# Down products of three tiles moved to another PSUM bank, three filler groups dropped, and the order of calls on all engines changed

**Trace summary.** One profiled execution on the slowest core, in us unless ns is written; L12 is line 12 of the kernel. 1 busy time (PEld: TensorE's weight loads), 2 busy tenths in 40 slices (PEclk: granted clock), 3 DMA queues, 4 the chain that ended last, 5 costly groups with the idle time before them and its releaser, 6 DMA issues.

```text
span 124.3 us, 3209 instructions; the slowest of 8 cores (122.4 to 124.3 us)
## 1 busy us (share of the span) xinstructions
PE 115.2 (93%) x1330; PEld 92.2 (74%) x1330; DVE 83.1 (67%) x155; ACT 77.3 (62%) x129; POOL 40.2 (32%) x52
## 2 busy tenths in 40 slices
PE   6989999999999999969997999899998999979981
PEld 1848899989899888858886978697684584738360
DVE  2387784149971599617976879437968936794661
ACT  4017968725597985799866597787676544850200
POOL 2000000773879515429745603780001511000000
PEclk9999999988888999999999999999999999999999
DMA  4689999999000069400000000000000020202002
GB/s 47 183 259 285 270 300 369 332 305 312 34 13 11 3 175 341 167 11 5 0 0 5 5 0 0 0 5 0 0 5 0 0 84 8 84 0 84 3 0 84
DMA packets 5870, 11.78 MB, mean 95 GB/s; under 512 B 672, under 2 KB 1056, under 8 KB 5856
## 3 DMA queue, kind: packets, MB, share of 16 engines
q1 hardware_dynamic: 5728, 11.45, 29.8%
q0 software_dynamic: 128, 0.13, 0.3%
HBM read 10.53 MB, written 1.05 MB: 93 GB/s over the span
## 4 chain that ended last, share of the span: by engine, by line
PE 61%; DMA 13%; ACT 9%; DVE 7%; issue 4%; SPq 3%; DVEq 0%; ACTq 0%
PE bank L419 23%; PE bank L580 13%; DMA hid<-downT 7%; DMA s<-wqT 6%; PE bank L560 6%; PE bank L538 3%; PE bank L605 3%; PE bank L480 3%; ACT u L869 2%; PE bank L506 2%; PE bank L393 2%; PE bank L489 2%; PE bank L628 1%; SPq L327 1%; PE bank L374 1%
## 5 line engine op out<-in xcount | busy, mean ns | idle before, releaser
L580 PE MATMUL bank<-had_signs,u_hi 128*128 128x512 f32 x32 | 13.2, 412 | 0.5 <-DVE u_lo L1132 0.4
L1360 POOL TENSOR_TENSOR s<-s,srow 128x512 f32<-128x512 f32 x8 | 8.4, 1046 | 14.9 <-DVE srow L1075 14.8
L580 PE MATMUL bank<-had_signs,u_lo 128*128 128x512 f32 x32 | 12.6, 395 | 0.0
L1347 POOL TENSOR_TENSOR wv_lo<-v_kd,wv_hi 128x1024 fp32r<-128x1024 f32 x2 | 4.7, 2382 | 19.6 <-ACT wv_hi L748 19.6
L1053 DVE SCALAR_TENSOR_TENSOR s<-bank,cst_sb 128x512 f32<-128x512 f32 x8 | 5.2, 687 | 8.5 <-PE bank L480 8.5
L289 POOL TENSOR_TENSOR gT<-gT 128x256 f32<-128x256 f32 x12 | 8.5, 734 | 5.6 <-ACT gT L807 5.3
L1386 POOL TENSOR_SCALAR sc<-sc,wsum 128x1 f32<-128x1 f32 x4 | 1.1, 264 | 26.0 <-DVE sc L1155 26.0
L419 PE MATMUL bank<-h_hi,wq_hi 128*128 128x256 f32 x32 | 9.3, 292 | 0.0
L560 PE MATMUL bank<-q1T,up_w 128*128 128x128 bf16 x128 | 8.2, 219 | 1.1 <-issue 0.9
L419 PE MATMUL bank<-h_hi,wq_lo 128*128 128x256 f32 x32 | 9.2, 286 | 0.0
L419 PE MATMUL bank<-h_lo,wq_hi 128*128 128x256 f32 x32 | 9.2, 286 | 0.0
(11 more groups left out here) (143 smaller groups left out, 341.8 us busy)
## 6 DMA issues: line engine op xcount, KB each, us to landing
x_in<-x SPq DMA_DIRECT2D x4, 256.0 KB, 6.8
k_bd<-wkT SPq DMA_DIRECT2D x4, 256.0 KB, 6.1
s<-wqT SPq DMA_DIRECT2D x4, 256.0 KB, 7.8
v_kd<-wvT SPq DMA_DIRECT2D x1, 1024.0 KB, 11.5
late<-upT SPq DMA_DIRECT2D x1, 1024.0 KB, 15.9
hid<-upT SPq DMA_DIRECT2D x1, 1024.0 KB, 17.9
late<-downT SPq DMA_DIRECT2D x1, 1024.0 KB, 8.2
hid<-downT SPq DMA_DIRECT2D x1, 1024.0 KB, 8.4
```

Source lines behind the costliest of these rows:

```text
L580: mm = pe.matmul(dst, piece[:, 4 * half + m, :], block_signs[m], start=(m == 0 and piece is u_hi), stop=(m == 3 and piece is u_lo))
L1347: pool.tensor_tensor(part(w_lo["wv"], *k), staged("wv", *k), part(w_hi["wv"], *k).bitcast(F32), ALU.subtract).then_inc(p_wvlo, 1)
L1360: pool.tensor_tensor(s[:, c % 2, heads(r), :], s[:, c % 2, heads(r), :], srow[:, 2, heads(r)].unsqueeze(2).broadcast_to([P, 8, T]), ALU.mu ...
```

**Timings so far.**

| what | value |
|---|---|
| three runs, us | 125.25, 124.55, 126.86; median 125.25 |
| profiled execution, us | 126.08, with a span of 124.3 on its slowest core |
| TensorE busy | 115.2 us, 93% of the span |
| VectorE / ScalarE / GpSimd busy | 83.1 / 77.3 / 40.2 us |
| mean granted TensorE clock of the eight cores | 0.974 to 0.992 |

**Computes.**

```python
def hbitlinear(x, w, bits):
    xq = act_quant(fwht(x), bits)          # Hadamard transform, then 8-bit quantization per token
    wq = weight_quant(w)                   # ternary weights
    return jnp.einsum('bsd,fd->bsf', xq, wq)
...
x = x + attn(cond(x, itok_B_0_7, w1, bias), Wq, Wk, Wv, Wo)         # 16 heads of 32, causal, ALiBi
x = x + ffn(cond2(x, itok_B_1_198, w2), w_up, w_down)               # hbitlinear 512->1024, relu^2, hbitlinear 1024->512
```

**Patch.**

`down` of tiles 0 to 2 writes bank 6 in place of bank 3, and `add_out` reads it there; `hadamard1` keeps bank 3. The waits that the shared bank needed change with it. Three `fill_c` groups (3, 5 and 3 matmuls) are dropped, the group ahead of the last tile's second transpose goes from 13 to 7, and fillers write bank 7. The call lists of TensorE, ScalarE, VectorE and GpSimd are reordered throughout; the later part of TensorE's and parts of VectorE's and ScalarE's are shown.

```diff
             def fill_c(c, n):
                 pe.wait_ge(a_g, c + 1)
-                keep_clock(n, up_w[:, 0, :], bank[6])
+                keep_clock(n, up_w[:, 0, :], bank[7])
...
                 if f == 0:
                     pe.wait_ge(a_qk, 2 * JOBS)
-                elif f < LAST:
+                else:
                     pe.wait_ge(a_y1, f)
-                else:
-                    pe.wait_ge(d_out, f - 2)
...
                 pe.wait_ge(a_q2t, f + 1)
                 if f == 0:
                     pe.wait_ge(d_fready, 4)
-
-                if f + 2 < NPAIR:
-                    pe.wait_ge(a_y1, f + 3)
+                    pe.wait_ge(a_g, NPAIR)
                 else:
                     pe.wait_ge(d_out, f)
                 for k in range(FC):
-                    mm = pe.matmul(bank[3], q2T[:, k, :], down_w[:, k, :], start=(k == 0), stop=(k == FC - 1))
+                    mm = pe.matmul(bank[6], q2T[:, k, :], down_w[:, k, :], start=(k == 0), stop=(k == FC - 1))
...
 # TensorE
             scores(1)
             pv(0)
             v_product(1)
-            v_product(2)
-            turn_p(1, 0)
             o_product(0)
             qk(15)
+            cond2(0)
+            turn_p(1, 0)
             turn_p(1, 1)
-            cond2(0)
-            w_total(1)
+            v_product(2)
             scores(2)
             pv(1)
+            w_total(1)
+            hadamard1(0)
             v_product(3)
-            hadamard1(0)
             o_product(1)
...
             up(1, 1)
-            hadamard1(2)
             o_product(3)
             turn_q1(2)
+            cond2(3)
+            up(2, 0)
+            turn_q2(0)
+            up(2, 1)
+            hadamard1(3)
             hadamard2(1, 0)
-            up(2, 0)
-            cond2(3)
-            up(2, 1)
             hadamard2(1, 1)
-            turn_q2(0)
-            fill_c(3, 3)
+            turn_q1(3)
             down(0)
-            hadamard2(2, 0)
-            turn_q2(1)
-            hadamard1(3)
-            hadamard2(2, 1)
-            fill_c(3, 5)
-            turn_q1(3)
-            down(1)
             up(3, 0)
             up(3, 1)
+            hadamard2(2, 0)
+            hadamard2(2, 1)
+            turn_q2(1)
+            hadamard2(3, 0)
+            down(1)
             turn_q2(2)
-            fill_c(3, 3)
+            hadamard2(3, 1)
             down(2)
-            hadamard2(3, 0)
-            hadamard2(3, 1)
-            keep_clock(13, up_w[:, 0, :], bank[6])
+            keep_clock(7, up_w[:, 0, :], bank[7])
             last_turn_q2(1)
             last_turn_q2(0)
             fill_c(3, 2)
...
 # ScalarE
             copy_pt(1, 0)
-            w_abs_sum(1, 0)
-            w_abs_sum(1, 1)
-            copy_qk(15)
             copy_pt(1, 1)
             copy_g(0)
+            copy_qk(15)
+            w_abs_sum(1, 1)
+            copy_v(2)
+            copy_o(1)
             w_round(1, 0)
...
 # VectorE
-                dve.scalar_tensor_tensor(out_sb[:, f % 2, :], bank[3], sc2[:, f % 2, 5:6], x_in[:, f, :], ALU.mult, ALU.add).then_inc(d_out, 1)
+                dve.scalar_tensor_tensor(out_sb[:, f % 2, :], bank[6], sc2[:, f % 2, 5:6], x_in[:, f, :], ALU.mult, ALU.add).then_inc(d_out, 1)
...
             add_x(3)
             farthest_stage(1, 1)
-            clip(1, 1)
             round2(0)
+            turn_g(3)
+            lo_u(1, 0)
+            max1(3)
             lo_u(1, 1)
-            turn_g(3)
+            scale1(3)
             farthest_stage(2, 0)
+            farthest_stage(2, 1)
+            round1(3)
+            lo_u(2, 0)
             max2(1)
...
             lo_u(3, 0)
+            max2(2)
+            scale2(2)
             lo_u(3, 1)
-            add_out(2)
+            round2(2)
             last_max2(0)
+            add_out(1)
             last_max2(1)
             scale2(3)
+            add_out(2)
             last_round2()
```

More of the change, by code:

```diff
@@ L656, in _ @@
             qk(4)
+            qk(5)
             cond1(2)
             cond1(3)
-            qk(5)
             qk(6)
@@ L665, in _ @@
             qk(10)
-            v_product(0)
-            turn_p(0, 0)
             qk(11)
@@ L670, in _ @@
             qk(13)
+            v_product(0)
+            w_total(0)
+            turn_p(0, 0)
             turn_p(0, 1)
-            w_total(0)
             qk(14)
@@ L690, in _ @@
             turn_p(2, 1)
+            cond2(1)
             turn_q1(0)
-            cond2(1)
             scores(3)
+            up(0, 0)
             pv(2)
-            up(0, 0)
             up(0, 1)
@@ L699, in _ @@
             hadamard2(0, 0)
+            cond2(2)
+            turn_p(3, 0)
+            turn_p(3, 1)
             hadamard2(0, 1)
-            turn_p(3, 0)
-            cond2(2)
+            pv(3)
             turn_q1(1)
-            turn_p(3, 1)
+            hadamard1(2)
             up(1, 0)
-            pv(3)
             up(1, 1)
-            hadamard1(2)
             o_product(3)
             turn_q1(2)
+            cond2(3)
[3 more added lines that the diff above has]
+            hadamard1(3)
             hadamard2(1, 0)
-            up(2, 0)
-            cond2(3)
-            up(2, 1)
             hadamard2(1, 1)
-            turn_q2(0)
-            fill_c(3, 3)
+            turn_q1(3)
             down(0)
-            hadamard2(2, 0)
-            turn_q2(1)
-            hadamard1(3)
-            hadamard2(2, 1)
-            fill_c(3, 5)
-            turn_q1(3)
-            down(1)
             up(3, 0)
             up(3, 1)
+            hadamard2(2, 0)
[3 more added lines that the diff above has]
+            down(1)
             turn_q2(2)
-            fill_c(3, 3)
+            hadamard2(3, 1)
             down(2)
-            hadamard2(3, 0)
-            hadamard2(3, 1)
-            keep_clock(13, up_w[:, 0, :], bank[6])
+            keep_clock(7, up_w[:, 0, :], bank[7])
             last_turn_q2(1)
@@ L879, in _ @@
             copy_qk(0)
-            split_columns("wq", 0)
             split_columns("wk", 3)
             copy_qk(1)
+            split_columns("wq", 0)
+            copy_qk(2)
             split_columns("wq", 1)
-            copy_qk(2)
+            copy_qk(3)
+            copy_qk(4)
             split_columns("wq", 2)
-            copy_qk(3)
+            split_columns("wq", 3)
             copy_hi(2)
-            copy_qk(4)
-            split_columns("wq", 3)
             copy_hi(3)
             copy_qk(5)
+            copy_qk(6)
             split_w("wv", 0)
-            copy_qk(6)
-            split_w("wv", 1)
             copy_qk(7)
             copy_qk(8)
+            copy_qk(9)
+            split_w("wv", 1)
+            copy_qk(10)
             exp(0, 0)
-            copy_qk(9)
-            copy_qk(10)
+            copy_qk(11)
+            copy_qk(12)
             exp(0, 1)
+            copy_qk(13)
+            split_wo()
+            copy_pt(0, 0)
+            copy_pt(0, 1)
             copy_v(0)
[L902 to L906, removed]
             w_round(0, 0)
-            copy_qk(13)
+            copy_o(0)
             copy_qk(14)
             w_round(0, 1)
-            copy_o(0)
             exp(1, 0)
+            exp(1, 1)
             copy_v(1)
-            exp(1, 1)
+            w_abs_sum(1, 0)
             copy_pt(1, 0)
-            w_abs_sum(1, 0)
-            w_abs_sum(1, 1)
-            copy_qk(15)
             copy_pt(1, 1)
             copy_g(0)
+            copy_qk(15)
+            w_abs_sum(1, 1)
+            copy_v(2)
+            copy_o(1)
             w_round(1, 0)
-            copy_o(1)
-            copy_v(2)
             exp(2, 0)
@@ L931, in _ @@
             copy_q1t(0)
-            copy_o(2)
             relu(0, 0)
             square(0, 0)
+            copy_o(2)
             relu(0, 1)
@@ L939, in _ @@
             exp(3, 1)
+            w_round(1, 1)
             split_u(0, 1)
-            w_round(1, 1)
+            copy_g(2)
+            copy_pt(3, 0)
+            copy_pt(3, 1)
             scale_y1(1)
             copy_hid()
-            copy_g(2)
+            copy_o(3)
             copy_q1t(1)
-            copy_pt(3, 0)
-            copy_pt(3, 1)
             relu(1, 0)
-            copy_o(3)
             square(1, 0)
             relu(1, 1)
+            scale_y1(2)
             square(1, 1)
-            scale_y1(2)
-            split_u(1, 0)
             scale_y2(0)
             copy_q1t(2)
+            split_u(1, 0)
+            copy_g(3)
+            relu(2, 0)
             split_u(1, 1)
-            relu(2, 0)
-            copy_g(3)
+            copy_q2t(0)
+            relu(2, 1)
             square(2, 0)
-            relu(2, 1)
             square(2, 1)
-            copy_q2t(0)
+            scale_y1(3)
             split_u(2, 0)
+            copy_q1t(3)
+            split_u(2, 1)
             scale_y2(1)
[L966 to L970, removed]
             relu(3, 0)
             square(3, 0)
+            split_u(3, 0)
+            copy_q2t(1)
+            split_u(3, 1)
```

(92 more changed lines are left out.)

**Outcome.** Change in run time: -4.2%.

The changed kernel took 120.05 us (median of 4 runs, 119.16 to 120.30), where the kernel before, run beside it, took 125.50 (4 runs, 124.55 to 126.86). The ratio is 0.958, with a 95% interval of 0.949 to 0.966. The profiled execution took 120.07 us, and its span is 118.3.

The account below looks back on a forecast made before the run. TensorE was taken to bound the kernel, its late chain broken by trips to other engines. Gains 1.03 + 1.09 + 3.2 = 5.3 us, less 1.3, gave 125.25 - 4.0 = 121.25 us, range 118.8 to 124.0.

Parts of the forecast that it names:

- Fast, by filling gaps late in the kernel: From the second half of attention on, removing TensorE's fillers and waits gives 121.3 us; faster by over 2%, chance 0.73.
- 1.03 us of an eviction ahead of tile 0's down product is covered: Behind tile 0's second transpose, other matmul groups cover the eviction in which only three fillers ran: 1.03 us gained.
- 1.09 us from dropping five fillers: Ahead of tile 3's first transpose, five fillers on the chain of waits go away: 1.09 us gained.
- 3.2 us from tile 2's second Hadamard behind tile 3's up product: That Hadamard, about 4 us, fills the 3.66 us before tile 3's second Hadamard: 3.2 us gained, less a transpose.
- 1.3 us taken off for new waits: Tile 3's second conditioning close behind its output product, and VectorE's tile 3 butterflies behind other calls, cost 1.3 us.
- Sum of the late part, 4.0 us: From the second half of attention on: gains of 5.3 us less 1.3 us for new waits.
- The first half counts as nothing: Ahead of the late stage, the weight total's 0.8 us wait may go, but as much may return in attention: nothing.
- The rival, two waits of 3 us because VectorE or ScalarE comes late: At tile 3's butterflies or an attention step, TensorE waits: about 127.8 us; slower by over 2%, chance 0.07.

**Why the forecast of faster held, and which steps missed.**

The main cause: the new late order puts matmuls whose inputs are all there into the times in which TensorE waited, or ran fillers, for other engines. The stretch from tile 0's second Hadamard to the last down product went from 45.37 to 40.69 us, 4.68 of the 5.45 us measured. TensorE's fillers and waits in that stretch went from about 8.0 to 3.3 us, which is the whole of it. With only the late half of the order changed (and the fillers and the bank) the kernel took 120.52 us, with only the first half changed 124.46, where the kernel before took 125.78.

The sizes below are counted in the two traces, from the start of a filler group or a wait to the start of the call behind it.

- **Fast, by filling gaps late in the kernel.** It held. The forecast was 121.3 us (range 118.8 to 124.0), the time 120.05.
- **1.03 us of an eviction ahead of tile 0's down product is covered.** It held: that product now starts right behind another call, with no wait, and the 1.28 us of fillers and wait ahead of it are gone. The list of what covers it was misread. Between the transpose and the down product stand the second half of tile 2's up product, tile 3's first Hadamard and three other groups, 6.0 us in all, and not the whole up product and four others.
- **1.09 us from dropping five fillers.** It came in the new order (1.08 us), but mis-sized as a term of its own. With the fillers dropped and the order kept, the stretch shrank by only 0.45 us, since a wait of 0.48 us for the transpose's input stood behind them. In the new order that transpose has its input in time and does not wait.
- **3.2 us from tile 2's second Hadamard behind tile 3's up product.** It held, in mechanism and size. Fillers and waits on both sides of tile 3's second Hadamard took 1.28 + 0.22 + 3.43 = 4.93 us before and 2.13 after, 2.80 less, and 0.46 of what is left is a new cost that is counted below: 3.26. With that step alone undone the kernel took 124.97 us, which is more than the step's own worth, since undoing it opened two waits (1.27 and 1.95 us) and on some cores the granted clock was lower behind them.
- **1.3 us taken off for new waits.** The size was near, the causes were in part others. The wait of tile 3's second conditioning came as forecast (0.64 us). VectorE's butterflies of tile 3 (the additions and subtractions ahead of its second Hadamard) cost nothing. Instead tile 1's first transpose waits 0.48 us where it waited 0.20, and tile 2's output sum slipped into the last tile's chain and cost 2.45 - 1.99 = 0.46 us. Together 1.4.
- **Sum of the late part, 4.0 us.** It was 4.68. The three gains came to 1.28 + 1.08 + 3.26 = 5.6, the costs to 1.4, and two waits of 0.25 and 0.21 us, which the forecast had not counted, went too: 4.7.
- **The first half counts as nothing.** This is the step that missed, by 0.7 to 0.9 us (5.45 less 4.68 us; 0.7% of the time with the first half reordered alone), and its reason did not hold either. The wait for the weight total, which was to go and come back, differs by core, from nothing to 0.9 us, in the traces of either kernel. What vanished on every core is a wait of 0.6 to 1.2 us ahead of tile 0's up product, and what came, on some cores, are other waits of up to 1.6 us. For the median core little is left: with the first half reordered alone its span moved by 0.3 us. But the time is that of the slowest of eight cores, and that one came down from 123.67 to 122.71 us on the mean. What makes the cores lie closer stays open.
- **The rival, two waits of 3 us because VectorE or ScalarE comes late.** It did not come: the longest new waits are 0.64 us in the late stretch and, on some cores, 1.6 ahead of it. Its time was added up wrongly too, as 121.25 + 2 x 3 is 127.25 and not 127.8.

The second PSUM bank, though part of the change, brings nothing that can be measured: with the down products back in bank 3 the reordered kernel took 120.30 us. And the low clock of the profile before (0.81 between 24 and 36 us) was no part of the measured gain: a second trace of the same program ran at 1.0 with the same ratio in time, and none of the 38 executions of it that ran beside the other kernels shows such a dip.

**What to carry to other kernels.**

When TensorE is over 90% busy and its chain is broken by trips to other engines, move a call whose inputs are already there into each trip; fillers mark such places, but dropping them alone gives back only what no wait stands behind. Before crediting a new buffer, see whether in the new order the two users of the old one still meet. Compare two profiles by a stretch that is equal on all cores of a trace, and look at the granted clock first: here the first profiles differ by 6.0 us, of which about 1.7 was the clock of one execution.

**What the hardware showed that was not expected.**

- In the first profile of before the granted clock fell to 0.81 on all eight cores, for 5 to 15 us, under matmuls without a pause, and rose to 1.0 again under matmuls without a pause; that is neither the level of 1.2 nor of 2.4 GHz. On one die two cores fell near 19 us and the other two near 24. The dip cost 1.7 us on the die where it lasted 15. The same program ran later at 1.0, so the dip is not fixed by the program. The Trainium skill, page "TensorE: Matmul & The Clock Gate", section "Seeing it yourself", names a peak-current limiter that takes a die to 13/16 of the clock once three of its cores run dense matmuls, and holds it while the load lasts. The 0.81 of this trace agrees with the size; its rise to 1.0 under load, and the same load at 1.0 in the other traces, do not, and the measurement decides.
- Behind an idle stretch of 1.95 us ahead of a matmul group, the granted clock was down to 0.50 on three cores and stayed at 1.00 on the other five, in the same execution and at the same call; it cost 1.56 us on the core that was read. The Trainium skill, same page, section "What's actually happening", says that the default state is throttled and that activity releases the throttle; the trace of that core agrees, with 0.50 in the 2 us behind the idle stretch, 0.69 in the next 2 under matmuls, and 1.00 from then on.
